# Third stage of a six-stage transformer kernel: masks added in VectorE's maximum, four probability buffers, half of the scaling on GpSimd, new engine orders

### What is the reference?

```python
fused = x @ (Wa * col_scale)
q_tail = jnp.where(use_ra, K_low, Q_low)
k_tail = jnp.where(use_ra, Q_low, K_low)
Qf = jnp.concatenate([Q_std, q_tail], axis=-1)
Kf = jnp.concatenate([K_std, k_tail], axis=-1)
scores = jnp.einsum('bhtd,bhsd->bhts', Qf, Kf) * scale
scores = jnp.where(causal[None, None], scores, jnp.finfo(scores.dtype).min)
attn = jax.nn.softmax(scores, axis=-1)
out = jnp.einsum('bhts,bhsd->bhtd', attn, V)
y = out.transpose(0, 2, 1, 3).reshape(Bx, Tx, C)
return y @ Wp
...
x = _layernorm(x + _L0_ffn_ref(...), axis=-1)
```

### What was edited?

The mask is no longer written by TensorE: VectorE's `tensor_tensor_reduce` adds it, negates, stores the result to SBUF and takes the minimum; the exponential then reads SBUF with a scale of -1. The score banks are free after that. Four probability buffers replace two and move to another area of SBUF. The second head of pairs 0 to 5 is scaled by GpSimd, with `tensor_tensor` against a broadcast column, as is the rest on VectorE. The copy of the turned pair 3 goes to VectorE. TensorE turns pair p - 3 behind the scores of pair p; two pairs are scored before the values are projected. Signals of the projections come for queries and keys apart, and the fifth stage's turning of keys and its copies stand earlier. (The diff of the fourth stage, left out, only merges semaphores.)

```diff
--- before.py
+++ after.py
@@ -929,6 +929,12 @@
 
 
 
+BUFFERS = 4
+
+SHARED = PAIRS - 2
+
+VECTOR_PAIR = 3
+
 COUNT = HEADS // 2
 WINDOW = 2 * VD
 
@@ -946,27 +952,28 @@
     qmasked = a.cut(2, 2, P)
 
     values = a.cut(TILES, 2, COUNT // 2, 2, WINDOW)
-    probs = [a.cut(2, TOK) for _ in range(2)]
+    st.area_a.restart()
+    probs = [st.area_a.cut(2, TOK) for _ in range(BUFFERS)]
     probsT = [a.cut(2, TILES, P) for _ in range(4)]
     yT = a.cut(2, P)
-    negmax, rowsum, rinv = ([a.cut(2) for _ in range(2)] for _ in range(3))
+    negmax, rowsum, rinv = ([a.cut(2) for _ in range(BUFFERS)] for _ in range(3))
     scale, swap = a.cut(2), a.cut(2)
     factors = a.cut(4, 2)
     rowmask, roww = st.ra_rowmask, st.ra_roww
     lam, lam_prod, lam_sum, lam_exp = st.da_lam, st.lam_prod, st.lam_sum, st.lam_exp
     lam_summed = sem("da_lam_summed")
 
...
     before = st.norms[-1]
     n = st.norm(sem, [OWN], lambda t: out[:, 0:DM], (normturn,))
     n.scale_later = True
     fold.add_keys_values(d, 0)
-    ring.add("ra_wqk", 0, d["ra_wqk"], projected, 2)
+    ring.add("ra_wqk", 0, d["ra_wqk"], projected, 4)
     ring.add("ra_wvo", 0, d["ra_wvo"], n.out_ready, n.end)
 
...
+    def kept(p):
+
+        return p + 1 - (p >= VECTOR_PAIR)
+
     def score(p):
 
         return st.score_banks[:, 2 * (p % 2):2 * (p % 2) + 2, 0:TOK]
@@ -989,6 +1000,7 @@
 
         fold.tensor_project(pe, 0)
         before.tensor(pe)
+        fold.tensor_turn(pe, 0)
         pe.wait_ge(before.xT_ready, before.end)
         pe.wait_ge(*ring.arrival("ra_wqk", 0))
         wqk = ring.weights("ra_wqk", 0, 2, DC, DM)
@@ -997,8 +1009,7 @@
                 for c in range(DC):
                     last = pe.matmul((qbank, kbank)[r][s][:, 0:TOK], wqk[:, r, c, tile_cols(s)], st.xT[:, c, :],
                                      start=c == 0, stop=c == DC - 1)
-            last.then_inc(projected, 1)
-        fold.tensor_turn(pe, 0)
+                last.then_inc(projected, 1)
 
         def project_values():
             pe.wait_ge(*ring.arrival("ra_wvo", 0))
@@ -1015,21 +1026,21 @@
             s = p // (PAIRS // 2)
             pe.wait_ge(qmasked_ready, p // 2 + 1)
             if p >= 2:
-                pe.wait_ge(exp_ready, 2 * (p - 1))
-            for j in range(2):
-                pe.matmul(score(p)[:, j, :], st.identb, st.mask[:, P:P + TOK], start=True, stop=False)
+                pe.wait_ge(max_ready, 2 * (p - 1))
             for j, i in enumerate(heads_of(p)):
                 rows = slice(i // 2 * WINDOW, (i // 2 + 1) * WINDOW)
-                last = pe.matmul(score(p)[:, j, :], qmasked[rows, s, i % 2, :], kT[rows, s, :], start=False, stop=True)
+                last = pe.matmul(score(p)[:, j, :], qmasked[rows, s, i % 2, :], kT[rows, s, :], start=True, stop=True)
             last.then_inc(scored, 1)
 
         def turn_probs(p):
             if p >= 2:
-                pe.wait_ge(probsT_ready, p - 1)
+                pe.wait_ge(*((probsT_dve, 1) if p - 2 == VECTOR_PAIR else (probsT_ready, kept(p - 2))))
             if p == PAIRS - 2:
                 for _ in range(5):
                     pe.matmul(turn[p % 2][:, 0:TOK], st.identb, st.mask[:, 0:TOK], start=True, stop=True)
             pe.wait_ge(probs_ready, p + 1)
+            if p < SHARED:
+                pe.wait_ge(probs_shared, p + 1)
             for j in range(2):
                 bank = turn[p % 2]
                 if p == PAIRS - 1 and j:
@@ -1037,13 +1048,16 @@
                     pe.wait_ge(probs_ready, p + 2)
                     bank = spare
                 for t in range(TILES):
-                    last = pe.transpose(bank[:, tile_cols(2 * j + t)], probs[p % 2][:, j, tile_cols(t)], st.ident[:])
+                    last = pe.transpose(bank[:, tile_cols(2 * j + t)], probs[p % BUFFERS][:, j, tile_cols(t)],
+                                        st.ident[:])
             last.then_inc(turned, 1)
 
         def weigh(p):
 
             s = p // (PAIRS // 2)
-            pe.wait_ge(probsT_ready, p + 1 + (p == PAIRS - 1))
+            pe.wait_ge(probsT_ready, kept(p))
+            if p >= VECTOR_PAIR:
+                pe.wait_ge(probsT_dve, 1 + (p == PAIRS - 1))
             for t in range(TILES):
                 for pair in (p - 1, p):
                     for j, i in enumerate(heads_of(pair)):
@@ -1066,40 +1080,40 @@
                 if p % (PAIRS // 2) == 0:
                     pe.wait_ge(k_ready, p // (PAIRS // 2) + 1)
                 scores(p)
-            if p == 0:
+            if p == 1:
                 project_values()
-            if p == 2:
+            if p == 3:
+                fold.tensor_fold_keys(pe, 0)
                 pe.wait_ge(values_act, 1)
                 pe.wait_ge(values_dve, 1)
-            if p == 2:
-                fold.tensor_fold_keys(pe, 0)
-            if 2 <= p < PAIRS + 2:
-                turn_probs(p - 2)
-            if p == PAIRS + 1:
-                project_out(0)
-                weigh(p - 4)
-            if p == 4:
+            if p == 6:
                 pe.wait_ge(fold.folded_ready, 1)
-            if p >= 4 and p % 2 == 0 and p != PAIRS:
-                weigh(p - 3)
+            if p in (6, 8):
+                weigh(p - 5)
+            if p == PAIRS + 2:
+                weigh(PAIRS - 3)
+            if p >= 3:
+                turn_probs(p - 3)
+        weigh(PAIRS - 1)
+        project_out(0)
         project_out(1)
 
     def scalar(act):
+        fold.scalar_project(act, 0)
         before.scalar(act)
-        fold.scalar_project(act, 0)
-        act.wait_ge(lam_summed, 1)
-        act.activation(lam_exp, lam_sum, ACT.Exp).then_inc(st.lam_ready, 1)
+        fold.scalar_turn(act, 0)
         act.wait_ge(factors_ready, 1)
         for s in range(2):
-            act.wait_ge(projected, s + 1)
+            act.wait_ge(projected, 2 * s + 1)
             act.activation(cross[:, s, 0:P], qbank[s][:, P:TOK], ACT.Copy,
                            scale=factors[:, 0, s:s + 1]).then_inc(crossed, 1)
             act.activation(cross[:, s, P:3 * P], qbank[s][:, 0:TOK], ACT.Copy,
                            scale=factors[:, 3, s:s + 1]).then_inc(crossed, 1)
-        fold.scalar_turn(act, 0)
+        act.wait_ge(lam_summed, 1)
+        act.activation(lam_exp, lam_sum, ACT.Exp).then_inc(st.lam_ready, 1)
 
         def keep_values():
-            act.wait_ge(projected, 3)
+            act.wait_ge(projected, 5)
             act.wait_ge(cleared, 1)
             for s in range(2):
                 for odd in range(2):
@@ -1107,18 +1121,16 @@
             last.then_inc(values_act, 1)
 
         def exps(p):
-            act.wait_ge(max_ready, p + 1)
-            if p >= 2:
-                act.wait_ge(turned, p - 1)
             for j in range(2):
-                act.activation(probs[p % 2][:, j, :], score(p)[:, j, :], ACT.Exp,
-                               bias=negmax[p % 2][:, j:j + 1],
-                               accum_out=rowsum[p % 2][:, j:j + 1]).then_inc(exp_ready, 1)
+                act.wait_ge(max_ready, 2 * p + j + 1)
+                act.activation(probs[p % BUFFERS][:, j, :], probs[p % BUFFERS][:, j, :], ACT.Exp,
+                               bias=negmax[p % BUFFERS][:, j:j + 1], scale=-1.0,
+                               accum_out=rowsum[p % BUFFERS][:, j:j + 1]).then_inc(exp_ready, 1)
 
         def keep_turned(p):
             act.wait_ge(turned, p + 1)
             if p >= 4:
-                act.wait_ge(weighed, p - 3 + p % 2)
+                act.wait_ge(weighed, 2 * (p // 2) - 2)
             heads = 1 if p == PAIRS - 1 else 2
             act.activation(probsT[p % 4][:, 0:heads, :, :],
                            turn[p % 2][:, 0:heads * TOK].rearrange("p (j t n) -> p j t n", j=heads, t=TILES),
@@ -1128,17 +1140,17 @@
             act.wait_ge(weighed, (s + 1) * PAIRS // 2)
             act.activation(yT[:, s, :], ybank[s][:, 0:P], ACT.Copy).then_inc(yT_ready, 1)
 
-        for p in range(PAIRS + 2):
-            if p == 2:
-                fold.scalar_fold_keys(act, 0)
+        for p in range(PAIRS + 3):
             if p < PAIRS:
                 exps(p)
-            if p == 0:
+            if p == 1:
                 keep_values()
+            if p >= 3 and p - 3 != VECTOR_PAIR:
+                keep_turned(p - 3)
+            if p == 3:
+                fold.scalar_fold_keys(act, 0)
             if p == PAIRS:
                 keep_y(0)
-            if p >= 2:
-                keep_turned(p - 2)
         keep_y(1)
 
     def vector(dve):
@@ -1163,26 +1175,38 @@
 
         def maxima(p):
             dve.wait_ge(scored, p + 1)
-            dve.tensor_reduce(negmax[p % 2], score(p), X_AXIS, ALU.max, negate=True).then_inc(max_ready, 1)
+            if p >= BUFFERS:
+                dve.wait_ge(turned, p - BUFFERS + 1)
+            for j in range(2):
+                dve.tensor_tensor_reduce(probs[p % BUFFERS][:, j, :], score(p)[:, j, :], st.mask[:, P:P + TOK], -1.0,
```

(77 more changed lines are left out.)

### What does the profiler show before the change?

How to read it: one execution, slowest core, us unless ns; L and a number is a source line. 1 busy time by engine, 2 the same in 40 slices (tenths; PEclk the granted TensorE clock), 3 DMA queues, 4 the chain that set the end, 5 groups by cost and what they waited for, 6 DMA issues and landing times.

```text
span 248.4 us, 4153 instructions; the slowest of 8 cores (246.3 to 248.4 us)
## 1 busy us (share of the span) xinstructions
PE 226.9 (91%) x1386; PEld 178.4 (72%) x1386; DVE 151.3 (61%) x457; ACT 130.3 (52%) x414; POOL 90.6 (36%) x62
## 2 busy tenths in 40 slices
PE   6699999999999999899868999799989898899992
PEld 1578999999997666788644765458647665799991
DVE  0188767667667685657946586359968574633222
ACT  3155646646545334798562577433371697685230
POOL 1056655654613721632304000029204000399900
PEclk9999999999999999999999999999999999999999
DMA  5998799762520420096001600059769269930000
GB/s 107 324 339 269 164 311 303 136 168 87 169 87 16 154 84 1 20 278 256 1 1 20 233 3 0 3 178 308 255 200 320 116 206 295 322 132 3 0 0 21
DMA packets 10677, 36.59 MB, mean 147 GB/s; under 512 B 2080, under 2 KB 2976, under 8 KB 9504
## 3 DMA queue, kind: packets, MB, share of 16 engines
q1 hardware_dynamic: 10656, 36.33, 47.0%
HBM read 36.19 MB, written 0.13 MB: 146 GB/s over the span
## 4 chain that ended last, share of the span: by engine, by line
PE 57%; DVE 12%; issue 11%; POOL 9%; ACT 6%; DMA 2%; POOLq 0%; SPq 0%; ACTq 0%; DVEq 0%
POOL rounded L1810 8%; PE bank L375 7%; PE banks4to L431 5%; PE bank L719 4%; PE bank L384 3%; PE banks4to L1440 3%; PE banks4to L420 3%; PE banks4to L400 2%; DMA ring<-in_sa_qk 2%; PE banks4to L735 2%; PE banks4to L1457 2%; PE banks4to L409 2%; DVE area_a L539 2%; PE banks4to L1023 2%; PE banks4to L1269 2%
## 5 line engine op out<-in xcount | busy, mean ns | idle before, releaser
L172 POOL TENSOR_TENSOR rounded<-ring,rounded 128x1024 fp32r<-128x1024 f32 x18 | 42.8, 2379 | 44.3 <-DVE rounded L167 44.3
L278 POOL TENSOR_TENSOR rstd<-vareps,minus_half 128x1 f32<-128x1 f32 x8 | 4.6, 577 | 69.8 <-DVE vareps L258 43.4
L375 PE MATMUL bank<-xs,rounded 128*128 128x256 f32 x168 | 24.8, 297 | 0.0
L375 PEld LDWEIGHTS bank<-xs,rounded 128*128 128x128 f32 x168 | 22.0, 191 | 0.9 <-issue 0.2
L493 ACT ACTIVATE area_a<-area_a 128x128 f32<-128x128 f32 (+1 forms) x32 | 14.3, 449 | 11.3 <-DVE area_a L530 11.3
L1942 DVE SCALAR_TENSOR_TENSOR area_c<-banks4to,area_c 128x96 f32<-128x96 f32 x32 | 7.9, 310 | 16.7 <-ACT area_c L1899 16.7
L500 ACT ACTIVATE area_a<-banks4to 128x384 f32<-128x384 f32 x16 | 7.9, 491 | 19.4 <-PE banks4to L409 19.4
L1810 POOL TENSOR_TENSOR rounded<-area_a,rounded 128x768 fp32r<-128x768 f32 x10 | 18.0, 1832 | 0.0
L922 POOL TENSOR_TENSOR area_b<-area_b,minus_half 128x4 f32<-128x4 f32 x8 | 8.1, 1009 | 19.4 <-DVE area_b L870 19.3
L431 PEld LDWEIGHTS banks4to<-rounded 128*128 128x128 f32 x96 | 12.9, 190 | 3.0 <-DVE rounded L550 0.9
L431 PE MATMUL banks4to<-rounded 128*128 128x256 f32 x96 | 14.5, 287 | 0.4 <-DVE rounded L550 0.4
(11 more groups left out here) (262 smaller groups left out, 575.7 us busy)
## 6 DMA issues: line engine op xcount, KB each, us to landing
area_a<-in_ex_w SPq DMA_DIRECT2D x5, 1152.0 KB, 15.5
ring<-in_fa_wqo SPq DMA_DIRECT2D x8, 512.0 KB, 7.3
ring<-in_sa_qk SPq DMA_DIRECT2D x7, 512.0 KB, 10.3
area_b<-in_ex_w SPq DMA_DIRECT2D x3, 1152.0 KB, 11.1
ring<-in_sa_wv SPq DMA_DIRECT2D x4, 512.0 KB, 10.1
ring<-in_sa_wo SPq DMA_DIRECT2D x4, 512.0 KB, 10.7
ring<-in_ca_wq SPq DMA_DIRECT2D x4, 512.0 KB, 4.4
ring<-in_ca_wo SPq DMA_DIRECT2D x4, 512.0 KB, 3.3
```

The lines of the kernel that those rows point to most:

```text
L172: pool.tensor_tensor(self.slots[s][:, 1, :], self.ring.weights(name, index, SLOT), self.slots[s][:, 0, :], ALU.subtract).then_inc(self.lo_ ...
L375: last = pe.matmul(dst, w[:, k, s, r, c, :], xs[:, m, c, :], start=first, stop=end)
```

### How long did it take before?

| what | value |
|---|---|
| time, median of 3 runs | 251.13 us (249.82 to 252.73) |
| profiled execution: its time, its span | 250.14 us, 248.4 us |
| cores' spans | 246.3 to 248.4 us |
| busy over the span | PE 226.9, DVE 151.3, ACT 130.3, POOL 90.6 us |
| third stage on the chain of waits | first projection at 135.78 us, output product ends at 161.32 us |
| maximum of pair 7 | starts at 154.90 us |
| copy of a turned pair, ACT, 128 x 512 | 600 ns, 7 times |
| reciprocal, DVE, 128 x 2 | 156 ns, 8 times |
| tensor_tensor in SBUF of 128 x 256, POOL, in stage four | 655 ns |
| tensor_tensor of 128 x 256 f32, DVE, in other stages | 420 ns |
| accumulator read behind a masked maximum, DVE, stage one | 82 ns |

### What happened to the run time?

Faster: a run takes 1.4% less time than it did.

The kernel after took 247.26 us (median of 4 runs), that of before 251.16 us on the same chip; the ratio is 0.986 with a 95% interval of 0.981 to 0.991, so it is 1.4% faster (0.9% to 1.9%). One of the four executions of after took 256.57 us, with two cores at a granted clock of 0.93, and the ratio leaves such executions out.

What follows compares the result with a forecast made beforehand. It took the third stage's loop to be held by ScalarE's reading of the score banks; 2.1 us (loop) + 0.44 + 0.22 (start), less about 0.2 (copy), some 2.6 us, gave 248.5 us, range 247.0 to 250.6.

Steps and rivals of the forecast that it cites:

- What bound the loop: Third stage's loop: a pair's scores wait until ScalarE has read the bank; freeing it after the maximum leaves the busiest engine.
- The price of the masks: Third stage: two mask products, 0.22 us less before the first maximum; two masked maxima 0.84 instead of 0.70 us on VectorE.
- The pace of the loop: Third stage, per pair: VectorE about 1.6 us, ScalarE 1.62 us, against 1.97 us before; over seven pairs 2.1 us gained.
- the forecast 0.2: Third stage: the 0.6 us copy moved to VectorE takes about 0.2 us off the gain.
- GpSimd's half: Third stage's scaling: GpSimd's share takes about 0.66 us and fits in the loop.
- The feared stretching of VectorE by GpSimd: Third stage: shared memory access adds 0.2 us per VectorE operation; with late handovers 2.3 us a pair, kernel about 253.8 us.
- The start: Third stage before the first maximum: 0.44 us from turning keys elsewhere plus 0.22 us from two mask products less.
- The two terms: Third stage's start: first scores 0.44 us earlier as the turning of keys moves; two mask products less, 0.22 us.
- The drain: End of the third stage: 161.32 - 155.60 = 5.7 us, to stay unchanged.
- The later stages: After the third stage: they start from its result and should keep its gain.

### Why was the prediction right in its size and wrong in its cause?

The prediction was 248.5 us, about 2.6 us less than before, and 247.26 us was measured, within its range of 247.0 to 250.6. The third stage gave 3.05 us: it took 22.49 us instead of 25.54. That the size came out near is in part luck, since most of it was added up from a mechanism that turned out to be worth 0.14 us. Point by point:

**What bound the loop: wrong.** The prediction said that the scores of a pair waited until ScalarE had read the bank, and that freeing the bank after the maximum would take the exponential out of the chain. With this release put back alone, the new kernel's stage went from 22.49 to 22.63 us: it is worth 0.14 us there. What held the loop was TensorE's program order. The weighing of earlier pairs, which waited for ScalarE's copy, and the mask products both stood ahead of the scores of the next pair. The old kernel with only the weighing moved behind the next scores took 24.34 us for the stage instead of 25.54 (-1.20), with only the mask products left out 24.02 us (-1.52), and with both 22.94 us (-2.60 of the 3.05 us that the whole change gave). That is the main cause of the measured gain. The variant with both edits still frees the banks by the exponentials and has two probability buffers. The wrong reading came from a chain in which maximum and exponential do stand behind one another; but behind the exponential it goes on to the copy, the weighing and the mask product, and those pieces decide why the exponential is on it: ScalarE's copy comes behind its exponentials, and the weighing waits for the copy.

**The price of the masks: missed.** The prediction counted two mask products of 0.22 us once, ahead of the first maximum. Left out of the old kernel alone, they gave nothing there: its first maximum stayed at 5.32 us into the stage, held by VectorE. They cost in the loop, where the old chain of waits holds 1.41 us of them behind the first maximum and 1.52 us were won. On VectorE the mask is nearly free: the two masked maxima of a pair start 0.34 to 0.35 us apart, about 0.69 us for both, against 0.70 us for the plain one that they replace; the prediction gave them 0.84 us.

**The pace of the loop: mis-sized.** VectorE was priced at 1.6 us a pair by mean durations. By starts, a free pair takes 1.22 us on VectorE. ScalarE, priced at 1.62 us, is the slower one with 1.46 us (the exponentials of pairs 4, 5 and 6 start at 147.13, 148.59 and 150.05 us). From the first maximum to that of pair 7 the loop took 11.34 us instead of 13.81, 2.47 us less, where the prediction had 2.1 less 0.2. That is 1.62 us a pair in the mean, the prediction's price by luck: the seven steps from maximum to maximum are 1.09, 1.95, 1.98, 1.22, 1.22, 1.42 and 2.46 us, and no engine's pace sets them all. The last one has the copy that moved to VectorE in it: VectorE waited 0.55 us for the turning of pair 3 and copied it for 0.69 us. The scores of pair 7 ended at 150.70 us and its maximum started at 151.25 us; by this estimate the copy cost up to 0.55 us there, not the forecast 0.2. The old kernel with only the masks left out and the weighing moved ran this loop in 10.97 us, so the rest of the change, taken together, gave the loop nothing: it is 0.37 us slower.

**GpSimd's half: fits, with another price.** It took 0.85 us and not the forecast 0.66, and is hidden. With all scaling on VectorE the stage takes 23.10 us, 0.61 us more, since VectorE then needs 1.56 us a pair and is full. The feared stretching of VectorE by GpSimd, the strongest way to a slower kernel, is not there: VectorE's product takes 423 ns beside GpSimd, 422 ns with nothing on GpSimd and 420 ns in other stages of the old kernel. The Trainium skill, page "GPSIMD Engine Reference", section "1. Specifications", names such contention for VectorE instructions with two SBUF inputs; these products have two, and VectorE's time shows none of it. Whether GpSimd's own 0.85 us has to do with it, no run here shows.

**The start: 0.91 instead of 0.66 us, with one term missing.** The two terms were the turning of keys and the masks on TensorE, and for the scores they fit: the first scores ended 4.38 us into the stage instead of 5.00, 0.62 us earlier. What the prediction left out is VectorE's order. In the old trace VectorE masked two further halves of the queries (L1161, from 140.71 us on) just ahead of the first maximum, which started at 141.09 us though the scores were there at 140.78 us; in the new one it takes that maximum as soon as the scores are there (139.91 us). By the traces that wait of about 0.3 us is the rest of the 0.91 us. In the old order of VectorE, scores that came 0.22 us earlier (the masks left out) gave nothing; the new order alone was not tried.

**The drain: forecast to stay at 5.7 us, it grew by 0.27 us** (5.72 to 5.99 us from the end of the last maximum). On the chain after, the weighing of pairs 4 and 5 (0.57 us) stands ahead of the last turning, and both output products (1.09 us) behind the last weighing. That these are the reason is read from the chain, not tried. The output products are not needed for such a growth: the old kernel with the masks left out and the weighing moved has them in their old places and drains in 5.97 us. There ScalarE is still busy when the maximum of pair 7 ends and starts its exponentials 0.27 us later, not 0.03 us as before.

**The later stages: right.** From the stage's end to the end of the span it is 87.04 and 87.06 us.

The sum of what was measured: 0.91 us at the start, 2.47 us in the loop, less 0.27 us in the drain, is 3.11 us; less 0.06 us for the two maxima of pair 7 (0.76 us from start to end against 0.70) it is the stage's 3.05 us.

### What carries over to other kernels?

When a chain passes through an engine that takes its work in order, look at what stands in that engine's queue between the last wait and the work you care about; the buffer that the work also waits for may have been free for long. Work that must wait for another engine (here the weighing) belongs behind the work that feeds the loop, and small work that another engine can fold into an instruction it issues anyway (here the mask into the maximum) is worth moving even when its own time looks small. Price an engine's share of a loop by the starts of its instructions, not by their mean durations, which overlap.

### What did the runs show of the hardware?

TensorE's clock can fall in this stage. In the kernel after with the weighing ahead of the scores, TensorE idled 1.17 us for ScalarE and was busy 1.35 and 1.30 of 2.00 us in two stretches; after that the granted clock was 0.50 on six of eight cores, and the stage took 25.1 to 26.6 us instead of 23.22 us. Core 0 idled and worked the same up to there and kept a granted clock of 1.00, so what TensorE did in these stretches does not decide it alone. Where it had fallen, four turning products took 1.12 us instead of 0.66. In the kernel after with the banks freed by the exponentials again, whose stage takes 0.14 us more than that of the one after, one core of eight fell too (24.62 us). So a wait that costs 0.7 us by the chain cost 1.9 to 3.4 us more where the clock fell, and that on some cores of one execution only. The Trainium skill, page "TensorE: Matmul & The Clock Gate", section "What's actually happening", describes a gate with two states, half and full rate, set by how busy TensorE has been; the two levels agree, 0.50 and 1.00, but the core that did the same and kept its clock shows that more goes into it than these stretches of work. In the profiled execution of the kernel after no core fell.

Two instructions of VectorE in a row on 128 x 256 numbers, of 419 to 423 ns each, started 0.34 to 0.35 us apart where nothing held the second, in the new kernel and in the one with nothing on GpSimd, whether they read PSUM (the masked maxima) or SBUF (the products).

Score products of TensorE on different groups of 32 rows overlapped: in the kernel after the eight of pairs 0 and 1, issued one behind the other, took 0.71 us together (from 139.16 us), where the four of one pair took 0.70 us. Whether this helped the stage was not tried.
